# A graph layer with residual and layer norm: splits behind the residual, copies ahead of the deviation, other units at the end

## What was changed

The last four batches make one unit of four (t = 0) and two units of two (t = 1); there are 17 units in place of 18. In its loop VectorE adds the residual before it splits a group, not after; in the prologue the split of group 2 goes behind the attention's low half. ScalarE copies first, takes the deviation of the previous unit between its two copies, and normalises the previous unit behind them, not the one before that ahead of them; an added square root of one column stands ahead of the loop. Of the last unit VectorE normalises both batches, and the unit before it is shared by POOL and ScalarE. The last stores are cut to fit.

```diff
-    UNITS = [(q, t, 0, QB) for q in range(NQ - 1) for t in range(T)]
-    UNITS += [(NQ - 1, t, b, 2) for b in (0, 2) for t in range(T)]
+    UNITS = [(q, t, 0, QB) for q in range(NQ) for t in range(T)][:-1]
+    UNITS += [(NQ - 1, T - 1, b, 2) for b in (0, 2)]
...
-        EARLY = 11
+        EARLY = 12
...
             sp.wait_ge(normed_s, LAST - 1)
-            sp.dma_start(out_v[q][:, 0:2], xb[:, q, 0:2, :, :]).then_inc(stored, 16)
-            sp.wait_ge(normed_p, 2)
-            sp.dma_start(out_v[q][:, 2:4, 0], xb[:, q, 2:4, 0, :]).then_inc(stored, 16)
-            sp.wait_ge(normed_v, 1)
+            sp.dma_start(out_v[q][:, :, 0], xb[:, q, :, 0, :]).then_inc(stored, 16)
+            sp.wait_ge(normed_s, LAST)
+            sp.wait_ge(normed_p, 1)
+            sp.dma_start(out_v[q][:, 0:2, 1], xb[:, q, 0:2, 1, :]).then_inc(stored, 16)
+            sp.wait_ge(normed_v, 2)
             sp.dma_start(out_v[q][:, 3, 1], xb[:, q, 3, 1, :]).then_inc(stored, 16)
...
-            for u in range(NU - 2):
+            for u in range(NU - 1):
...
                 shift_of(u)
-            for b in range(2):
-                normalise(LAST - 1, b)
-            normalise(LAST, 0)
+            normalise(LAST - 1, 0)
...
+            act.activation(sqrt_col[:, :], eps_col[:, :], ACT.Sqrt)
+
             for u in range(NU):
-                if 2 <= u <= LATE:
-                    normalise(u - 2, range(UNITS[u - 2][3]))
-                if u > LATE:
+                if T_HEAD + u < NG:
+                    copy_xt(T_HEAD + u)
+                if 1 <= u <= LATE + 1:
+                    deviation(u - 1)
+                if H_HEAD + u < NG:
+                    copy_h_hi(H_HEAD + u)
+                if 1 <= u <= LATE:
+                    normalise(u - 1, range(UNITS[u - 1][3]))
+                if u > LATE + 1:
 
                     half = UNITS[u - 2][3] // 2
                     normalise(u - 2, range(half))
                     deviation(u - 1)
                     normalise(u - 2, range(half, 2 * half))
-                elif u >= 1:
-                    deviation(u - 1)
-                if T_HEAD + u < NG:
-                    copy_xt(T_HEAD + u)
-                if H_HEAD + u < NG:
-                    copy_h_hi(H_HEAD + u)
             deviation(LAST)
+            normalise(LAST - 1, range(1, 2))
             q = NQ - 1
-            act.wait_ge(normed_p, 3)
+            act.wait_ge(normed_v, 1)
             act.dma_start(out_v[q][:, 2, 1], xb[:, q, 2, 1, :]).then_inc(stored, 16)
...
             dve.reciprocal(rinv[:, :], rowsum[:, :]).then_inc(rinv_ok, 1)
-            split_h_lo(2)
             dve.wait_ge(at_hi_ok, 1)
...
-            for g in range(3, H_HEAD):
+            for g in range(2, H_HEAD):
                 split_h_lo(g)
...
             for u in range(NU):
+                add_residual(u)
                 if H_HEAD + u < NG:
                     split_h_lo(H_HEAD + u)
-                add_residual(u)
                 if u > EARLY:
                     invert(u - 1)
                 statistics(u)
...
             dve.wait_ge(rstd_ok, NU)
-            dve.tensor_scalar(xb[:, q, b0 + nb - 1, t, :], xb[:, q, b0 + nb - 1, t, :], mv[:, LAST, nb - 1, 0:1],
-                              rstd[:, LAST, nb - 1:nb], ALU.subtract, ALU.mult).then_inc(normed_v, 1)
+            for b in range(nb):
+                dve.tensor_scalar(xb[:, q, b0 + b, t, :], xb[:, q, b0 + b, t, :], mv[:, LAST, b, 0:1],
+                                  rstd[:, LAST, b:b + 1], ALU.subtract, ALU.mult).then_inc(normed_v, 1)
```

More of the change, by code:

```diff
@@ L105, in gnn_resnorm_kernel @@
         rstd = sb("rstd", [P, NU, QB])
+        sqrt_col = sb("sqrt_col", [P, 1])
         neg_mean = sb("neg_mean", [P, NU, QB])
```

## The program it belongs to

```python
m = adj > 0
idx = jnp.cumsum(m.reshape(-1).astype(jnp.int32)) - 1
vals = e[0][idx].reshape(adj.shape)
A = softmax(jnp.where(m, vals, -9e15), axis=1)        # 256 x 256
h0 = einsum('bnf,fg->bng', x, W[0]); h1 = einsum('bnf,fg->bng', x, W[1])
out = einsum('ij,bjg->big', A * M, h0) + einsum('ij,bjg->big', A * (1 - M), h1) + bias   # M: identity
y = x + out
return (y - mean(y)) / sqrt(var(y) + 1e-5)            # over the features
```

## Where the time went without the edit

| | |
|---|---|
| time, median of 2 runs | 80.79 us (80.67 to 80.92) |
| the profiled execution: its time, its span | 80.95 us, 79.2 us |
| PE, DVE, ACT, POOL busy | 85%, 68%, 63%, 64% of the span |
| chain that ended last | DVE 36%, ACT 28%, PE 17%, issue 11% |

### Its profile

One profiled execution on the slowest core, in us unless ns is written; L12 is line 12 of the kernel. 1 busy time (PEld: TensorE's weight loads), 2 busy tenths in 40 slices (PEclk: granted clock), 3 DMA queues, 4 the chain that ended last, 5 costly groups with the idle time before them and its releaser, 6 DMA issues.

```text
span 79.2 us, 1475 instructions
## 1 busy us (share of the span) xinstructions
PE 67.6 (85%) x459; PEld 57.6 (73%) x459; DVE 53.8 (68%) x205; ACT 50.0 (63%) x121; POOL 51.0 (64%) x81
## 2 busy tenths in 40 slices
PE   4999999979999999999999999999979999960000
PEld 1345898949898998989897969696949889950000
DVE  1197989170939393949494948585858699996930
ACT  0607549837576676767675858585849483999710
POOL 6202066499989494949494949494949496872390
PEclk9999999999999999999999999999999999999555
DMA  1899999910000007000700061006100510061734
GB/s 23 274 276 350 325 361 350 319 40 8 0 0 0 0 4 264 13 0 0 256 9 0 0 241 37 0 0 223 42 0 0 207 58 0 4 235 38 265 133 133
DMA packets 9308, 8.88 MB, mean 112 GB/s; under 512 B 466, under 2 KB 9172, under 8 KB 9300
## 3 DMA queue, kind: packets, MB, share of 16 engines
q1 hardware_dynamic: 8880, 8.59, 32.5%
q10 hardware_dynamic: 420, 0.20, 0.9%
HBM read 4.59 MB, written 4.19 MB: 111 GB/s over the span
## 4 chain that ended last, share of the span: by engine, by line
DVE 36%; ACT 28%; PE 17%; issue 11%; POOL 3%; POOLq 1%; DVEq 0%
DVE stats L502 13%; DVE xb L495 12%; ACT h_hi L260 8%; ACT xb L271 7%; ACT xt L255 6%; DVE mv L508 6%; ACT std L265 6%; PE ps_o L369 5%; PE ps_h L338 3%; PE ps_x L328 3%; POOL xb L226 2%; DVE h_lo L431 1%; PE ps_o L338 1%; POOLq L41 1%; PE ps_o L410 1%
## 5 line engine op out<-in xcount | busy, mean ns | idle before, releaser
L271 ACT ACTIVATE xb<-xb,shift,rstd 128x128 f32<-128x128 f32 x60 | 25.0, 485 | 1.1 <-POOL shift L221 1.0
L204 POOL TENSOR_TENSOR xb<-xs,bias_sb 128x512 f32<-128x512 f32 x16 | 20.5, 1285 | 3.6 <-issue 3.6
L210 POOL TENSOR_TENSOR xt<-xt,diag_row 128x512 f32<-128x512 f32 x16 | 20.4, 1287 | 2.0 <-ACT diag_row L294 2.0
L431 DVE TENSOR_TENSOR h_lo<-ps_h,h_hi 128x512 fp32r<-128x512 f32 x15 | 10.3, 689 | 10.5 <-ACT h_hi L260 10.5
L363 PE MATMUL ps_o<-w_diff,xt 128*128 128x128 f32 x128 | 17.2, 275 | 0.0
L338 PE MATMUL ps_h<-w_sb,xt 128*128 128x128 f32 x120 | 16.3, 279 | 0.9 <-ACT xt L255 0.6
L338 PEld LDWEIGHTS ps_h<-w_sb,xt 128*128 128x128 f32 x120 | 14.7, 191 | 2.4 <-ACT xt L255 2.2
L363 PEld LDWEIGHTS ps_o<-w_diff,xt 128*128 128x128 f32 x128 | 15.9, 192 | 0.2
L265 ACT ACTIVATE std<-mv,eps_col 128x4 f32<-128x4 f32 (+1 forms) x18 | 5.3, 295 | 15.1 <-DVE mv L508 15.1
L502 DVE BATCH_NORM_STATS2 stats<-xb 128x6 f32<-128x128 f32 x64 | 14.1, 281 | 0.4
L495 DVE SCALAR_TENSOR_TENSOR xb<-ps_o,rinv,xb 128x512 f32<-128x512 f32 (+1 forms) x18 | 12.1, 675 | 0.0
(11 more groups left out here) (81 smaller groups left out, 53.5 us busy)
## 6 DMA issues: line engine op xcount, KB each, us to landing
xs<-in_x_dram SPq DMA_DIRECT2D x16, 256.0 KB, 6.3
out_dram<-xb SPq DMA_DIRECT2D x7, 512.0 KB, 2.9
adj_sb<-in_adj_dram SPq DMA_DIRECT2D x1, 256.0 KB, 2.8
out_dram<-xb SPq DMA_DIRECT2D x1, 256.0 KB, 2.1
w_sb<-in_L_gnn_W_dram ACTq DMA_DIRECT2D x1, 128.0 KB, 4.9
out_dram<-xb SPq DMA_DIRECT2D x1, 128.0 KB, 1.8
out_dram<-xb SPq DMA_DIRECT2D x1, 64.0 KB, 1.7
out_dram<-xb ACTq DMA_DIRECT2D x1, 64.0 KB, 1.6
```

What stands on the lines that cost most here:

```text
L204: pool.tensor_tensor(xb[:, q, half:half + 2, :, :].rearrange("p b t f -> p (b t) f"), xs[:, g, :, :, :].rearrange("p b t f -> p (b t) f"), ...
L210: pool.tensor_tensor(xt[:, g, :, :, :].rearrange("p b t n -> p b (t n)"), xt[:, g, :, :, :].rearrange("p b t n -> p b (t n)"), diag_row[:, ...
L271: ins = act.activation(xb[:, q, b0 + b, t, :], xb[:, q, b0 + b, t, :], ACT.Identity, bias=shift[:, u, b:b + 1], scale=rstd[:, u, b:b + 1])
L431: dve.tensor_tensor(h_lo[:, q, :, half:half + 2, :], h_bank(g)[0][:, :, :, :], h_hi[:, q, :, half:half + 2, :].bitcast(fp32), ALU.subtract ...
```

## Timing with the edit

Run time went down by 5.8%.

The kernel after takes 76.0 us (median of 11 runs, from 75.62 us); the ratio to the kernel before is 0.9419, with a 95% interval of 0.9383 to 0.9456. Measured beside it, the kernel before took 80.86 us (median of 10 runs). In some executions, of whatever kernel, the time was two to four per cent longer; the medians count them, the ratios and their intervals leave them out. The profiled execution has a span of 74.5 us, where before it was 79.2: 4.7 us less.

A forecast was written before the change was run, and what follows sets the result against it. The prediction took a ring of two engines, not TensorE, to bound the kernel where the change acts. Its terms, 4.0 + 0.5 + 0.7 - 0.4 = 4.8 us saved, gave 76.0 us, range 74.8 to 78.4.

The forecast's parts named there:

- a ring of VectorE and ScalarE: In the loop before: residual, statistics, aggregates, deviation, two copies, split, next residual; claimed to bind at 4.00 us a unit.
- The pace: From the residual at 20.23 to that at 63.81: eleven units, each 0.36 us shorter, 4.0 us gained.
- TensorE's round: TensorE alone, read from mixes at 19.53 and 45.00, seven units apart: 3.64 us each, expected to set the new pace.
- The change cuts the ring twice: In the loop: residual no longer behind a split; copies for TensorE and the split no longer all behind the deviation.
- VectorE's own round: VectorE's work per unit in the loop after: estimated at about 3.3 us, under TensorE's 3.64.
- The start: Before the loop's pace: 0.5 us from the attention's low half ahead of one split, 0.7 us from an earlier first residual.
- The end: After the residual at 63.81: two short residuals more, POOL's three normalisations lost, a split still to do; 0.4 us worse.
- The strongest way to the other side: In the loop: the ring may close again at 4.2 us a unit, about 83 us; slower by over 2% got 0.04.

## Looking back

### Why the prediction was right

The main cause is the one that was forecast. Before, a ring of VectorE and ScalarE set the pace, 4.00 us a unit: residual, statistics, aggregates, deviation, two copies, split, and the next residual behind the split. The change takes the split out of the residual's way and a copy out of the split's way, and TensorE, which needs 3.61 us, sets the pace. The number that shows it: with both loop orders undone and all else kept, the residuals were 4.01 us apart and the kernel took 80.73 us, with both in place 3.61 us and 76.0 us.

From the timeline of the kernel before, TensorE's mix of the eighth unit (the second unit's starts at 19.53) and a weight load behind it:

```profile
41.21 0.70 PE L354 MATMUL ps_o<-h_hi,at_hi 128*128 128x512 f32 x2
...
43.19 0.97 PEld L338 LDWEIGHTS ps_h<-w_sb,xt 128*128 128x128 f32 x8 [0.15 <-ACT xt L255]
```

- **The pace, forecast as 0.36 us less for each of eleven units, 4.0 us: right, and measured 4.3.** TensorE's round was read as 3.64 us from seven distances between its mixes in the kernel before. The first six, from 19.53 to 41.21, are 3.61 us each, the pace that its chain now shows; the seventh, to 45.00, is 3.79 and already holds a first wait for a copy, 0.15 us at 43.19. So a unit gains 0.39 us. Only the last of the eleven, where no group is transposed any more, gains 0.33: 3.19 us, before 3.52.
- **"The change cuts the ring twice": right, and more than was said.** Either cut is enough. With the split put back ahead of the residual the ring is 4.00 less one copy, 3.52 us, seen in the first distances, and the kernel took 76.19 us. With ScalarE's order put back the residual runs beside the copies, and the kernel took 76.02 us. One cut of 0.48 us suffices because the ring was only 0.39 us slower than TensorE; what is cut beyond that becomes idle time: VectorE waits 0.53 us a unit for TensorE, with ScalarE's order put back as well as with both edits. So the second edit buys no time that these runs can tell.
- **VectorE's own round, forecast as about 3.3 us, an estimate given without its rows: safe but too large.** It takes 3.08 us, 0.36 of them waiting for ScalarE's deviation. ScalarE is busy 13.30 of 16 us in the stretch shown below, so it too stays under TensorE's pace.
- **The start, forecast as 0.5 us from the attention's low half ahead of one split and 0.7 us from the first residual no longer behind a split, 1.2 us: nearly right.** The first residual starts 1.0 us earlier. Counted from the start of the copy of the attention's high half (14.09 before, 14.19 after), which takes out how late the prologue ran, it comes after 6.14 us before and 5.04 after; with both loop orders undone, after 5.55. So the new prologue brought 0.6 us and the loop orders 0.5.
- **The end, forecast as 0.4 us worse: 0.6 measured.** The split behind the twelfth residual (0.60 us in the chain) was counted, and so was the loss of POOL's three normalisations, of which the kernel after keeps one. What was not counted: near the end one residual waits 0.45 us for POOL's addition of the bias, which stands in POOL's order behind the shift of an earlier unit. It is the new unit of four batches that needs this addition so early: with the old units and the new loop orders the same residual, the fifteenth, comes 1.96 us behind the one before it, with the new units 2.49. Whether moving that addition forward would shorten the time was not tried. With the old units the whole stretch took 16.4 us, with the new ones 16.0, so in these two executions the new units still win.
- **The strongest way to the other side, the ring closing again at 4.2 us a unit, because the split still needs a copy behind the deviation:** it did not. The copy does still stand there, but the residual goes ahead of the split.

How could a kernel with TensorE 85% busy gain from orders on other engines? Windows of 28 to 44 us, of the kernel before and then of the kernel after (window, its length, then busy us and count of each engine, granted clock, DMA share, GB/s):

```profile
28.00:44.00 16.00, 16.00 (x117) 14.53 (x116) 11.10 (x45) 11.17 (x29) 11.56 (x17) 1.00 0.19 68
```

```profile
28.00:44.00 16.00, 16.00 (x120) 14.77 (x119) 11.81 (x52) 13.30 (x31) 12.52 (x18) 1.00 0.23 82
```

TensorE is busy without a gap in either, at the granted clock of 1.00. Before, it ran ahead of the ring: at 45.00 us it began its ninth mix, when VectorE had just begun the seventh residual, at 44.27. The wait of 0.15 us at 43.19 is the only one for another engine that its weight loads show in this window. VectorE, in the ring that set the end, was busy 11.10 of 16 us. The Trainium skill, in Perfetto Trace Analysis, section Identifying the Most-Contended Engine, says to optimize the engine with the highest occupancy first, and to judge TensorE's headroom by its share of peak throughput (MFU) and by the busy share of its weight loads. By the weight loads TensorE would be the bound in this window already before (14.53 us of weight loads in 16), while the chain of waits and the residuals' distances show that it did not set the end; the measurement decides. What held was the distance between like instructions, engine by engine: 3.61 on TensorE, while it ran ahead, against 4.00 on VectorE.

### What to carry to other kernels

Measure the distance between like instructions on each engine in the steady stretch, also where one engine shows no gap, for it may be running ahead; the largest is the pace, and the chain of waits over one such distance names the ring. Then look for the link that the next step doesn't need: an operation that waits for another engine, placed in program order ahead of one that doesn't, puts that wait into the ring. Cut only until the next pace is reached, since the second cut bought nothing here.

### What was not expected of the hardware

The added square root of one column brings the function's table in earlier. In the kernel before the load stood between the copy at 18.92 and the first deviation at 22.32; in the kernel after it lies in the prologue. The timeline of ScalarE after:

```profile
15.91 0.62 ACT L260 ACTIVATE h_hi<-ps_h 128x512 fp32r<-128x512 f32 x1
16.55 1.28 ACT L300 ACT_TABLE_LOAD   x1
17.85 0.20 ACT L300 ACTIVATE sqrt_col<-eps_col 128x1 f32<-128x1 f32 x1
```

From the end of the copy to the square root the switch takes 17.85 - 16.53 = 1.32 us, hardly more than the load's 1.28. The Trainium skill, in ScalarE: Activation LUTs, section What ACT_TABLE_LOAD costs, gives 1283 ns for the load, which agrees, and some 1380 ns of drain on top, which neither side of the load shows here. Before, ScalarE waited another 1.51 us behind the load for VectorE. After, the load does hold something back: the next copy of xt begins at 17.96, right behind the square root, though TensorE had finished its transposes at 17.35. TensorE shows no wait for that copy, so the move is worth nothing that these traces show, either way.
